# Newton and norm of the first six pairs on VectorE, low halves of q and of the weights on GpSimd, sums of squares ahead of y's low half

## The edit

For pairs 0 to 5 (`FILL_PAIRS`) the Newton rounds run on DVE with three operations each, directly behind the guess, followed by the norm and q's high half; q's low half runs on POOL, and ACT takes k's high half ahead of the second exponentials. For the later pairs these stay where they were. In every slot, the looped ones too, y's low half moves on DVE from ahead of the sums of squares to behind the first layer norm. The low halves of the six feed-forward weight pieces are made by POOL at the end of slots 1 to 3, no more by DVE.

```diff
@@ -116,6 +116,13 @@
     return not s.looped and (s.grp, s.q) == (0, 0)
 
 
+FILL_PAIRS = 6
+
+
+def filling(s):
+    return not s.looped and 0 <= GROUP * s.grp + s.q < FILL_PAIRS
+
+
 def wait(eng, sem, value):
 
     if not isinstance(value, int) or value > 0:
@@ -205,7 +212,7 @@
             return ffn_ps[(n if kind == "D" else GROUP + 2 * n + (kind == "U")) % 3]
 
         names = """x_in0 x_in1 x_in2 x_in3 c_in0 c_in1 c_in2 c_in3 w_in0 w_in1 gate_in out_stored
-            zeroed kz_zeroed ident_made const_made w_hi w_lo tanh_g gate_half
+            zeroed kz_zeroed ident_made const_made w_hi w_lo w_rest tanh_g gate_half
             bn1 mv1_done ve1_done rstd1_done xn_done tr_done tT_hi_done tT_lo_done qk_done v_done
             sq_done ss_done half_ms_done seeded newton nt1 nt2 nt3 norm_done hi_q hi_k lo_q lo_k qT_done kT_done
             v_taken s_done p_done pv_done oT_done o_done rinv_done attn_done x1_done bn2 mv2_done ve2_done rstd2_done yn_done
@@ -237,6 +244,12 @@
                 return []
             return [QKV_PIECES + 2 * s.q - 2, QKV_PIECES + 2 * s.q - 1]
 
+        def split_before(eng, i):
+
+            eng.wait_ge(S["w_lo"], min(i, QKV_PIECES))
+            if i > QKV_PIECES:
+                eng.wait_ge(S["w_rest"], i - QKV_PIECES)
+
         block = stack.enter_context(nc.Block())
 
 
@@ -244,7 +257,7 @@
         def _(sp):
             def load_weights(i):
                 if i >= 2:
-                    sp.wait_ge(S["w_lo"], i - 1)
+                    split_before(sp, i - 1)
                 dst = staged(i)
                 if i >= UP_PIECES:
                     dst = dst.rearrange("p (k n) -> p k n", n=DIM)
@@ -400,7 +413,7 @@
                     if (j, part) == (0, 0):
                         pe.wait_ge(S["gt_done"], s.group_count(CH, 1))
                         if not s.looped:
-                            pe.wait_ge(S["w_lo"], len(pieces))
+                            pe.wait_ge(S["w_rest"], len(pieces) - QKV_PIECES)
                     if j >= 3 and part == 0:
                         pe.wait_ge(S["out_ready"], s.group_count(GROUP, 2, j - 2))
                     o = ffn_bank(piece)[:, 0:DIM]
@@ -418,7 +431,7 @@
                     pe.wait_ge(S["yT_hi_done"], s.group_count(GROUP, 0))
                     pe.wait_ge(S["yT_lo_done"], s.group_count(GROUP, 0))
                     if not s.looped:
-                        pe.wait_ge(S["w_lo"], UP_PIECES)
+                        pe.wait_ge(S["w_rest"], UP_PIECES - QKV_PIECES)
                 n = 2 * c + up
                 if n < 3:
                     wait(pe, S["out_ready"], s.group_count(GROUP, 2, n + 2) if s.looped or s.grp > 1 else 0)
@@ -557,8 +570,11 @@
                 ffn_event(s.back(2), 1)
                 ffn_event(s.back(2), 2)
                 store_out(s.back(2))
+                if filling(s.back(1)):
+                    run(k_high, s.back(1))
                 run(exps, s.back(2), 1)
-                run(k_high, s.back(1))
+                if not filling(s.back(1)):
+                    run(k_high, s.back(1))
                 ffn_event(s.back(2), 4)
                 ffn_event(s.back(2), 3)
                 split_more(s)
@@ -582,10 +598,6 @@
                 dve.wait_ge(S["w_hi"], i + 1)
                 v.tensor_tensor(pieces[i][2], staged(i), pieces[i][1].bitcast(F32), ALU.subtract).then_inc(S["w_lo"], 1)
 
-            def split_more(s):
-                for i in split_in_slot(s):
-                    split_weights(i)
-
             def first_stats(s):
                 dve.wait_ge(x_in[s.q], s.group_count(16, -1))
                 v.bn_stats(st1[:, :], xbuf[:, s.q, :]).then_inc(S["bn1"], 1)
@@ -622,9 +634,21 @@
                 v.tensor_scalar(rqk[:, :].bitcast(I32), half_ms[:, :].bitcast(I32), -0.5, RSQRT_BITS,
                                 ALU.mult, ALU.add).then_inc(S["seeded"], 1)
 
+            def newton(s, n):
+
+
+                dve.wait_ge(S["seeded"] if n == 0 else S["newton"], s.done() if n == 0 else s.part(n, NEWTON))
+                v.tensor_tensor(nt[:, :], half_ms[:, :], rqk[:, :], ALU.mult).then_inc(S["nt1"], 1)
+                dve.wait_ge(S["nt1"], s.part(n + 1, NEWTON))
+                v.tensor_tensor(nt[:, :], nt[:, :], rqk[:, :], ALU.mult).then_inc(S["nt2"], 1)
+                dve.wait_ge(S["nt2"], s.part(n + 1, NEWTON))
+                v.scalar_tensor_tensor(out=rqk[:, :], in0=nt[:, :], scalar=-1.5, in1=rqk[:, :],
+                                       op0=ALU.add, op1=ALU.mult).then_inc(S["newton"], 1)
+
             def qk_norm(s):
                 dve.wait_ge(S["newton"], s.done(0, NEWTON))
                 wait(dve, S["lo_k"], s.done(1))
+                wait(dve, S["lo_q"], s.done(1))
                 v.tensor_tensor(qk32[:, :].rearrange("p (h d) -> p h d", d=HD),
                                 qk_ps[:, :].rearrange("p (h d) -> p h d", d=HD),
                                 rqk[:, :].unsqueeze(2).broadcast_to([P, 2 * HEADS, HD]), ALU.mult).then_inc(S["norm_done"], 1)
@@ -719,12 +743,17 @@
                 if not is_first(s):
                     run(first_stats, s)
                     run(first_mean, s)
-                run(y_lo, s.back(4))
                 run(sums_of_squares, s.back(1))
                 run(half_means, s.back(1))
                 run(guess, s.back(1))
+                if filling(s.back(1)):
+                    for n in range(NEWTON):
+                        run(newton, s.back(1), n)
+                    run(qk_norm, s.back(1))
+                    run(q_high, s.back(1))
                 if not is_first(s):
                     run(first_norm, s)
+                run(y_lo, s.back(4))
                 ffn_event(s.back(2), 0)
                 run(inverses, s.back(3))
                 run(normalize, s.back(3))
@@ -735,14 +764,14 @@
                 run(second_stats, s.back(3))
                 run(second_mean, s.back(3))
                 ffn_event(s.back(2), 2)
-                run(qk_norm, s.back(1))
-                run(q_high, s.back(1))
-                run(q_low, s.back(1))
+                if not filling(s.back(1)):
+                    run(qk_norm, s.back(1))
+                    run(q_high, s.back(1))
+                    run(q_low, s.back(1))
                 ffn_event(s.back(2), 3)
                 run(second_norm, s.back(3))
                 ffn_event(s.back(2), 4)
                 ffn_event(s.back(2), 5)
-                split_more(s)
 
             run(first_stats, FIRST)
             run(first_mean, FIRST)
@@ -787,8 +816,20 @@
                 pool.wait_ge(S["nt2"], s.part(n + 1, NEWTON))
                 g.tensor_tensor(nt[:, :], one_and_half[:, 0:1].broadcast_to([P, 2 * HEADS]), nt[:, :],
                                 ALU.subtract).then_inc(S["nt3"], 1)
-                pool.wait_ge(S["nt3"], s.part(n + 1, NEWTON))
+                pool.wait_ge(S["nt3"], s.part(n + 1 - NEWTON * FILL_PAIRS, NEWTON))
                 g.tensor_tensor(rqk[:, :], rqk[:, :], nt[:, :], ALU.mult).then_inc(S["newton"], 1)
+
+            def split_weights(i):
+
+                pool.wait_ge(S["w_hi"], i + 1)
+                g.tensor_tensor(pieces[i][2], staged(i), pieces[i][1].bitcast(F32), ALU.subtract).then_inc(S["w_rest"], 1)
+
+            def q_low(s):
+
+                pool.wait_ge(S["hi_q"], s.done())
+                q = qk32[:, 0:DIM].rearrange("p (h d) -> p h d", d=HD)
+                g.tensor_tensor(q4[:, :, 1:4:2, :], q.unsqueeze(2).broadcast_to([P, HEADS, 2, HD]), q4[:, :, 0:4:2, :],
+                                ALU.subtract).then_inc(S["lo_q"], 1)
 
             def k_low(s):
 
@@ -808,15 +849,19 @@
             def emit(s):
                 run(variance, s, mv1, ve1, "1")
                 run(rstd, s, ve1, rstd1, "1")
-                run(newton, s.back(1), 0)
-                run(newton, s.back(1), 1)
-                run(newton, s.back(1), 2)
+                if not filling(s.back(1)):
+                    for n in range(NEWTON):
+                        run(newton, s.back(1), n)
                 h_rest(s.back(2), 1)
                 run(variance, s.back(3), mv2, ve2, "2")
                 run(rstd, s.back(3), ve2, rstd2, "2")
+                if filling(s.back(1)):
+                    run(q_low, s.back(1))
                 run(k_low, s.back(1))
                 h_rest(s.back(2), 3)
                 h_rest(s.back(2), 5)
+                for i in split_in_slot(s):
+                    split_weights(i)
 
             slots(pool, emit)
 
```

## The computation

```python
def _layernorm(x): ...                       # (x - mean) / sqrt(var + 1e-5)
def _rmsnorm(t):
    return t * jax.lax.rsqrt(jnp.mean(t * t, axis=-1, keepdims=True) + 1e-6)

def attention(x, context):
    q, k, v = x @ Wq.T, context @ Wk.T, context @ Wv.T     # per head of 8
    q, k = _rmsnorm(q), _rmsnorm(k)
    attn = jax.nn.softmax(einsum('bhnd,bhmd->bhnm', q, k) * 8 ** -0.5)
    return einsum('bhnm,bhmd->bhnd', attn, v)

def ffn(x):
    return (silu(x @ w_gate.T) * (x @ w_up.T)) @ w_down.T

x = x + tanh(g_xattn[0]) * attention(_layernorm(x), ctx_2048)
x = x + tanh(g_ffn[0]) * ffn(_layernorm(x))
```

## The kernel as it stood

| what | value |
|---|---|
| median of 3 runs | 524.81 us (523.38 to 524.86) |
| profiled execution: own time, span | 524.39 us, 522.5 us |
| PE busy | 472.5 us, 90% of the span |
| DVE busy | 340.1 us, 65% |
| POOL busy | 303.6 us, 58% |
| ACT busy | 272.8 us, 52% |
| PE busy in 60 to 70 us, granted clock | 5.50 us of 10, 0.84 |
| PE busy in 70 to 80 us, granted clock | 6.99 us of 10, 0.67 |
| PE busy in 120 to 200 us, granted clock | 78.12 us of 80, 1.00 |

### Its profile

How to read it: one execution, slowest core, us unless ns; L and a number is a source line. 1 busy time by engine, 2 the same in 40 slices (tenths; PEclk the granted TensorE clock), 3 DMA queues, 4 the chain that set the end, 5 groups by cost and what they waited for, 6 DMA issues and landing times.

```text
span 522.5 us, 14538 instructions
## 1 busy us (share of the span) xinstructions
PE 472.5 (90%) x5504; PEld 401.5 (77%) x5504; DVE 340.1 (65%) x783; ACT 272.8 (52%) x586; POOL 303.6 (58%) x649
## 2 busy tenths in 40 slices
PE   3375667999999999999999999999999999979997
PEld 3354556887987888788987888788988888759887
DVE  5668655877578766687667766677577757734441
ACT  3456555665456655566366635665466635632340
POOL 1555555677376764677467755777467746722240
PEclk9668767999999999999999999999999999989999
DMA  7267444346463344434463343445464443320101
GB/s 221 42 157 166 89 94 82 65 80 83 83 102 74 70 81 104 84 70 75 81 122 75 70 77 95 75 82 83 78 105 82 82 80 78 49 41 1 40 1 40
DMA packets 117131, 42.58 MB, mean 81 GB/s; under 512 B 102992, under 2 KB 116304, under 8 KB 117072
## 3 DMA queue, kind: packets, MB, share of 16 engines
q1 hardware_dynamic: 112800, 37.50, 39.4%
q10 hardware_dynamic: 4272, 4.20, 2.4%
HBM read 12.32 MB, written 4.19 MB: 32 GB/s over the span
## 4 chain that ended last, share of the span: by engine, by line
PE 62%; DVE 10%; DMA 8%; SPq 6%; issue 4%; POOL 4%; ACT 3%; POOLq 0%; DVEq 0%; ACTq 0%
PE bank L304 18%; PE bank L306 16%; PE bank L305 16%; DMA kT<-kz 8%; PE bank L372 5%; SPq L271 3%; PE bank L357 3%; SPq L263 2%; DVE qk L628 2%; ACT hb L521 2%; PE bank L390 1%; DVE q L643 1%; PE bank L382 1%; POOL nt L784 1%; POOL rqk L791 1%
## 5 line engine op out<-in xcount | busy, mean ns | idle before, releaser
L806 POOL TENSOR_TENSOR h_lo<-hb,h_hi 128x512 fp32r<-128x512 f32 x64 | 82.5, 1288 | 54.9 <-ACT h_hi L525 54.9
L304 PE MATMUL bank<-yT_hi,wup_hi 128*128 128x512 f32 x256 | 105.5, 412 | 0.0
L306 PE MATMUL bank<-yT_hi,wup_lo 128*128 128x512 f32 x256 | 101.8, 398 | 0.0
L305 PE MATMUL bank<-yT_lo,wup_hi 128*128 128x512 f32 x256 | 101.8, 397 | 0.0
L471 ACT ACTIVATE p<-bank 128x512 f32<-128x512 f32 x128 | 69.4, 597 | 29.6 <-PE bank L357 28.9
L304 PE MATMUL bank<-wdn_hi,h_hi 128*128 128x256 f32 x256 | 74.2, 290 | 0.1
L304 PE MATMUL bank<-wqkv_hi,tT_hi 128*128 128x256 f32 x192 | 62.2, 324 | 11.9 <-DVE qk L628 7.6
L306 PE MATMUL bank<-wdn_hi,h_lo 128*128 128x256 f32 x256 | 71.7, 280 | 0.0
L305 PE MATMUL bank<-wdn_lo,h_hi 128*128 128x256 f32 x256 | 71.7, 280 | 0.0
L699 DVE SCALAR_TENSOR_TENSOR hb<-hb,bank 128x512 f32<-128x512 f32 x64 | 44.0, 688 | 36.0 <-ACT hb L521 35.6
L797 POOL TENSOR_TENSOR kz<-qk,kz 128x256 f16<-128x256 f32 x64 | 47.7, 765 | 30.9 <-ACT kz L504 30.9
(11 more groups left out here) (69 smaller groups left out, 991.7 us busy)
## 6 DMA issues: line engine op xcount, KB each, us to landing
xbuf<-x SPq DMA_DIRECT2D x32, 128.0 KB, 2.1
cbuf<-ctx_in SPq DMA_DIRECT2D x32, 128.0 KB, 2.2
out<-obuf ACTq DMA_DIRECT2D x7, 512.0 KB, 2.9
stage<-w_up SPq DMA_DIRECT2D x4, 512.0 KB, 5.0
kT<-kz SPq DMA_TRANSPOSE x64, 4.3
stage<-w_down SPq DMA_DIRECT2D x2, 512.0 KB, 5.3
stage<-w_qkv SPq DMA_DIRECT2D x2, 384.0 KB, 3.8
qT<-q SPq DMA_TRANSPOSE x32, 3.3
```

What stands on the lines that cost most here:

```text
L304: mm(o, lh, rh, start=first, stop=False)
L305: mm(o, lh, rl, start=False, stop=False)
L306: return mm(o, ll, rh, start=False, stop=last)
L806: g.tensor_tensor(h_lo[:, c, :], hb[:, c % 3, :], h_hi[:, c, :].bitcast(F32), ALU.subtract).then_inc(S["h_lo_done"], 1)
```

## A guess before measuring

It took the fill, the first 87 us before TensorE's matmuls fill the span, as the bound: slots of 12.0 against 12.2 us gain some 1 us, weight splits at most another 1 us, forecast 522.5 us, range 517 to 527.

## Measured

New time over old: 1.0153, so slower.

The changed kernel takes 532.42 us (median of 4 runs, 531.39 to 535.46) beside 524.84 us for the kernel before on the same chip: a ratio of 1.0153, with an interval of 1.0115 to 1.0191. It is slower by 8 us; 522.5 us had been forecast. Measured again on another chip it took 535.57 us, ratio 1.0182 [1.0133, 1.0230].

What follows compares the result with a forecast made beforehand.

Steps and rivals of the forecast that it cites:

- the Newton rounds gain 2.8 us a slot: In a fill slot, nine Newton steps on DVE take about 2.1 us and the norm comes 2.8 us earlier.
- the sum of squares 1.9 us: In a fill slot, the sum of squares need not wait 1.9 us for y's low half.
- the layer norm of the next pair, now behind Newton, gives all that back: In the fill, layer norm starts 4.35 us after the sum of squares, before 1.05; slot 12.0 against 12.2 us.
- the forecast's 4.75 and 8.4: Within a fill slot, the norm of x ends at 4.75 us and attend at 8.4, projection and squares at 12.0.
- 4.2 us less a wait of 0.9 us: Before, attend ended 4.2 us behind the layer norm's end, including a 0.9 us wait on kT that would go.
- another 1 us of gain at most: Weight splits leave DVE but take GpSimd about 2.6 us each, holding up first layer norms; at most 1 us gained.
- The strongest way to the other side: GpSimd's splits and q's low half delay layer norm statistics 1 us in three slots: 528 us; slower overall given 0.25.

Runs made afterwards that it cites:

- with the order mended: Changed kernel with layer norm and y's low half ahead of Newton, q's and k's low halves ahead of the variance: 1.0026; with splits on VectorE 0.9923.
- the whole change with all its faults mended: Changed kernel, splits on VectorE, layer norm, y's low half ahead of Newton; q's low half on GpSimd ahead of variance (521.29 us) or on VectorE (520.32 us).

## Looking back

### Why the prediction was wrong

The changed kernel loses its 8 us in the fill, the first slots, in which TensorE has attention alone. A slot goes from one pair's sum of squares to the next pair's, and at the seventh of these the changed kernel is 8.1 us behind, of 7.6 us in the whole trace. Two things cause it. VectorE's list was put in an order in which the next pair's layer norm, and behind it y's low half, wait for the Newton rounds; and the weight splits (the low halves of the feed-forward weights), now on GpSimd, hold a short operation of VectorE, the half means ahead of the guess. With the layer norm moved ahead of Newton, 6.3 us came back at the seventh sum of squares; with the splits on VectorE, 3.8 us; with both, 10.0 us, so that the fill was 1.9 us ahead of the kernel before: that much was left of what the Newton rounds and y's low half save. In time the order is shown: 1.0% less (528.2 us instead of 532.4), and 1.0% again with the splits on VectorE (526.4 instead of 532.3). The splits are not shown there with this order, 0.1% in both pairs of kernels, within the noise. With both mended the kernel was still 0.4% above the kernel before, instead of 1.5%.

- The forecast said that the Newton rounds gain 2.8 us a slot and the sum of squares 1.9 us. Right in kind: Newton takes 2.33 us instead of 4.84, the norm of q and k comes 2.5 us earlier after the sum of squares, and y's low half no longer stands before the sum of squares. Moving y's low half alone in the kernel before gave 521.6 us, 0.6% less than before.
- It said that the layer norm of the next pair, now behind Newton, gives all that back, so that the slot stays at 12.0 us against 12.2. The mechanism was right, and this is the first step that failed by size: two slots without weight splits took 12.75 and 12.58 us. The layer norm ended 4.99 us after the sum of squares, not 4.75, and from there to the end of attend (the product with v) it took 4.24 us, not the 3.65 us that lie between the forecast's 4.75 and 8.4. That figure does not follow from its own terms: 4.2 us less a wait of 0.9 us are 3.3 us, which would have made the slot 11.7 us. The wait did go, but the stretch was no shorter: its granted clock was 0.56 where it had been 1.00 in the stretch of the kernel before from which the 4.2 us were taken, attend ran in 1.08 us instead of 0.65, and each half of the scores in 0.61 instead of 0.41. A chain through TensorE was priced at a faster clock than the one it then ran at.
- It gave the weight splits "another 1 us of gain at most", and this step failed outright. It counted VectorE's time that the splits free and GpSimd's time that they take, and put what passes between the two engines at nothing. In three slots the half means, an operation of 0.20 us, took 1.41, 1.64 and 2.35 us and ended when GpSimd's split ended, and these slots were 2.4 to 2.7 us longer than before. With the sums of squares, half means and Newton's product in PSUM they took 0.23 us beside the same splits, and 4.3 us of the fill came back; so the hold goes by the tiles' place in SBUF, not by GpSimd's lateness. Of the Trainium skill the page "SBUF — State Buffer", section "Who interferes with whom", says that GpSimd shares VectorE's second pair of SBUF ports under a lock that is kept for a whole instruction, that a `tensor_scalar` can enter a mode which takes that pair, and that on this chip a `tensor_reduce` never does. The trace agrees on both: the half means, a `tensor_scalar`, waited for the end of the split, and the sum of squares, a `tensor_reduce` reading SBUF, ran in 0.69 us beside it.
- The strongest way to the other side had 528 us, by GpSimd's delay of the layer norm's statistics. The engine was the right one and the way was not: in the changed kernel the statistics were ready in time in all three slots with splits. Only with the layer norm moved ahead of Newton and the splits still on GpSimd did it wait for them, 0.5, 0.5 and 0.8 us.
- Why a faster Newton gained no time even after both repairs: the next limits stood right behind. With the layer norm ahead, the scores waited 7.5 us in three slots for y's low half, still behind Newton; with that ahead too (525.5 us), kT, the transposed k, came late, since GpSimd made the low halves of q and k only after the second layer norm's variance; with those ahead (521.3 us), the scores still had 6.9 us of waits that fit kT.
- What stays open is the price of the hold in the whole time. In the fill of single traces the splits' move to GpSimd cost 3.7 to 3.8 us in three pairs of kernels, and tiles in PSUM gave back 4.3 us; in time it was 0.1% (0.7 us) in two of these pairs, and in the third, with the order mended, 0.992 against 1.003, some 5 us. Nor is it shown why the kernel with both repairs, 1.9 us ahead in the fill of its trace, is 0.4% slower in the median.

### What to carry to other kernels

Before work is moved ahead in an in-order list, follow what now stands behind it: here the next pair's layer norm fed TensorE's transposes, and delaying it by 3.5 us cost more than the 2.5 us that the faster Newton rounds saved. Work given to GpSimd isn't free for VectorE: a long GpSimd instruction on SBUF can hold a short SBUF-to-SBUF operation of VectorE for its whole rest (0.20 us became 2.35), so long splits go where VectorE has no such operation on the path, or VectorE's tiles go to PSUM. Try the cheap part of a change by itself: moving y's low half alone (521.6 us) was worth as much as the whole change with all its faults mended (520.3 to 521.3 us).

### What the hardware showed that was not expected

The last 80 us differ between executions of one kernel. Two traces of the changed kernel, a stretch of 20 us that begins some 20 us after the last sum of squares, first the profile after and then another execution:

```profile
473.00:493.00 20.00, 20.00 (x210) 18.07 (x210) 8.68 (x21) 5.10 (x10) 5.30 (x7) 1.00 0.01 2
```

```profile
476.00:496.00 20.00, 20.00 (x187) 17.13 (x186) 7.76 (x19) 5.33 (x11) 5.26 (x7) 0.87 0.00 1
```

TensorE is busy throughout in both, and the granted clock is 1.00 in one and 0.87 in the other, a mean between the two levels of 2.4 and 1.2 GHz. In the 20 us before, TensorE was busy for 16.32 us at 1.00 and for 16.05 us at 0.96. From the last sum of squares to the end the first takes 76.9 us and the second 79.8. The second has 187 matmuls in these 20 us and the first 210; by estimate 23 matmuls of 20/210 us are 2.2 us, most of the difference. What made the clock fall in one execution and not in the other no run shows. It blurs comparisons of one trace each by as much as the effects looked for here, and so does the slot of the seventh sum of squares, 13.92 us at a granted clock of 0.98 and 15.93 at 0.89 in the same two traces. That is why the fill is compared by the start of the seventh one.

The hold is not confined to the splits. In the changed kernel the second layer norm's last step on VectorE, also a `tensor_scalar`, took 1.23 us at 76.93 beside GpSimd's low half of q (1.15 us from 76.86). With the low halves of q and k moved ahead of that layer norm's variance, and so out of its way, it took 0.41 or 0.42 us in each slot of the fill.
